# A two-layer expert kernel: the first expert's two weight matrices are split one after the other, on other engines, and three early loads change queues

### What does this kernel compute?

```python
def _L1_cond_ref(input_tensor, expert_idx, Wi, bi, Wo, bo, gamma, beta):
    Wi_b = Wi[expert_idx]          # 256 x 1024 for each sequence
    bi_b = bi[expert_idx]
    Wo_b = Wo[expert_idx]          # 1024 x 256 for each sequence
    bo_b = bo[expert_idx]
    ...
    h = jax.nn.gelu(jnp.einsum('bsh,bhi->bsi', input_tensor, Wi_b) + bi_b[:, None, :], approximate=False)
    o = jnp.einsum('bsi,bih->bsh', h, Wo_b) + bo_b[:, None, :]
    r = o + input_tensor
    ...
```

### What does the change do?

The first expert's matrices are treated one after the other in the way of the later experts: ScalarE rounds, GpSimd negates, and a summing transfer makes the low part; VectorE's two subtractions are gone. The raw load of Wo is asked for once x_t of the second pair has landed. Its rounding is placed in ScalarE's step 1, its negation and its summing transfer behind the issue of expert 1's loads; expert 1's raw Wo is loaded after that sum. The sort constants are loaded from ScalarE's queue, and x of the first two pairs from GpSimd's queue with semaphores of its own.

```diff
         @block.sync
         def _(sp):
             sp.dma_start(ids_i[:], ids).then_inc(s_ids, 16)
-            sp.dma_start(sort_sb[:], sort_c).then_inc(s_sort_c, 16)
             sp.dma_start(small_sb[:], small).then_inc(s_small, 16)
...
-            load(0, 0)
-            load(0, 1)
+            load(0, 0, x_elsewhere=True)
+            load(0, 1, x_elsewhere=True)
             load(0, 2)
             load(0, 3)
...
-            pool.wait_ge(s_sort_c, 16)
-            pool.dma_start(wi_rows(wi_raw[:]), wi_of(slice(0, 1))).then_inc(s_raw_wi, 16)
-            load_gb(slice(0, 1), 0)
-            pool.dma_start(wo_rows(wo_raw[:]), wo_of(slice(0, 1))).then_inc(s_raw_wo, 16)
-
-            pool.wait_ge(s_first_lo, 1)
-            tell(0, s_wi_split)
-            pool.wait_ge(s_first_lo, 2)
-            pool.wait_ge(s_gb, 32)
-            tell(1, s_wo_split)
-
-            pool.wait_ge(s_idx, 2)
-            pool.wait_ge(s_zeroed, 1)
...
+            first = slice(0, 1)
+            pool.wait_ge(s_sort_c, 16)
+            pool.dma_start(wi_rows(wi_raw[:]), wi_of(first)).then_inc(s_raw_wi, 16)
+            load_gb(first, 0)
+
+            pool.wait_ge(s_idx, 1)
+            for n in range(2):
+                load_x(pool, [table(pool, n * PER_PAIR + IN_SEQ + s, NSEQ - 1) for s in range(2)], n, s_x_first[n])
+            pool.wait_ge(s_first_hi, 1)
+            negate(wi_sb, 0, 1)
+            pool.dma_start(place(wi_sb, 0, 1), wi_raw[:], accum_op=ALU.add).then_inc(s_wi_sum, 16)
+            pool.wait_ge(s_xt[1], 32)
+            pool.dma_start(wo_rows(wo_raw[:]), wo_of(first)).then_inc(s_raw_wo, 16)
+            pool.wait_ge(s_wi_sum, 16)
+            tell(0, s_wi_split)
+            pool.wait_ge(s_idx, 2)
+            pool.wait_ge(s_zeroed, 1)
+            pool.wait_ge(s_raw_wo, 16)
+
+
             for r in range(1, NEXP):
                 e = ds(table(pool, r + EXPERT_AT, NEXP - 1), 1)
                 pool.dma_start(wi_rows(wi_raw[:]), wi_of(e)).then_inc(s_raw_wi, 16)
-                pool.dma_start(wo_rows(wo_raw[:]), wo_of(e)).then_inc(s_raw_wo, 16)
+                if r > 1:
+                    pool.dma_start(wo_rows(wo_raw[:]), wo_of(e)).then_inc(s_raw_wo, 16)
...
                 pool.dma_start(wi_rows(place(wi_sb, r, 0)), wi_of(e)).then_inc(s_wi_hi, 16)
                 pool.dma_start(wo_rows(place(wo_sb, r, 0)), wo_of(e)).then_inc(s_wo_hi, 16)
                 load_gb(e, r)
+                if r == 1:
+
+                    pool.wait_ge(s_first_hi, 2)
+                    negate(wo_sb, 0, 2)
+                    pool.dma_start(place(wo_sb, 0, 1), wo_raw[:], accum_op=ALU.add).then_inc(s_wo_sum, 16)
                 pool.wait_ge(s_wi_hi, 16 * r)
-                negate(wi_sb, r, 2 * r - 1)
+                negate(wi_sb, r, 2 * r + 1)
                 pool.wait_ge(s_raw_wi, 16 * (r + 1))
                 pool.dma_start(place(wi_sb, r, 1), wi_raw[:], accum_op=ALU.add).then_inc(s_wi_sum, 16)
+                if r == 1:
+
+                    pool.wait_ge(s_wo_sum, 16)
+                    pool.wait_ge(s_gb, 32)
+                    tell(1, s_wo_split)
+                    pool.dma_start(wo_rows(wo_raw[:]), wo_of(e)).then_inc(s_raw_wo, 16)
                 pool.wait_ge(s_wo_hi, 16 * r)
...
         @block.scalar
         def _(act):
+            act.dma_start(sort_sb[:], sort_c).then_inc(s_sort_c, 16)
...
             first_high(wi_raw, place(wi_sb, 0, 0), s_raw_wi)
-            first_high(wo_raw, place(wo_sb, 0, 0), s_raw_wo)
...
                 domains_high()
+                if t == 1:
+                    first_high(wo_raw, place(wo_sb, 0, 0), s_raw_wo)
...
-            for n, (raw, tile) in enumerate(((wi_raw, wi_sb), (wo_raw, wo_sb))):
-                dve.wait_ge(s_first_hi, n + 1)
-                nc.vector.tensor_tensor(place(tile, 0, 1), raw[:], place(tile, 0, 0), ALU.subtract)\
-                    .then_inc(s_first_lo, 1)
```

More of the change, by code:

```diff
@@ L271, in bass_adapter_moe @@
         s_first_hi = sem("s_first_hi")
-        s_first_lo = sem("s_first_lo")
+        s_x_first = [sem(f"s_x_first{k}") for k in range(2)]
         s_negated = sem("s_negated")
@@ L361, in store, with load_x @@
                           o_sb[SEQ * s:SEQ * s + SEQ, k, :]).then_inc(s_out[k], 16)
+        def load_x(eng, seqs, k, landed):
+            for s in range(2):
+                eng.dma_start(x_sb[SEQ * s:SEQ * s + SEQ, k, :], x[ds(seqs[s], 1)].rearrange("o s d -> (o s) d"))\
+                    .then_inc(landed, 16)
         def iterations(eng, step, first, last, turns):
@@ L380, in _, with load @@
             sp.dma_start(ids_i[:], ids).then_inc(s_ids, 16)
-            sp.dma_start(sort_sb[:], sort_c).then_inc(s_sort_c, 16)
             sp.dma_start(small_sb[:], small).then_inc(s_small, 16)
-            def load(u, k):
+            def load(u, k, x_elsewhere=False):
                 *seqs, dom0, dom1 = neighbours(sp, (u * RING + k) * PER_PAIR + IN_SEQ, [NSEQ - 1] * 2 + [NDT - 1] * 2)
@@ L393, in load @@
                         .then_inc(s_dw[k], 16)
-                for s in range(2):
-                    sp.dma_start(x_sb[SEQ * s:SEQ * s + SEQ, k, :], x[ds(seqs[s], 1)].rearrange("o s d -> (o s) d"))\
-                        .then_inc(s_x[k], 16)
+                if not x_elsewhere:
+                    load_x(sp, seqs, k, s_x[k])
             sp.wait_ge(s_idx, 1)
-            load(0, 0)
-            load(0, 1)
+            load(0, 0, x_elsewhere=True)
+            load(0, 1, x_elsewhere=True)
             load(0, 2)
@@ L469, in _ @@
                 load_gb(e, r)
+                if r == 1:
+                    pool.wait_ge(s_first_hi, 2)
+                    negate(wo_sb, 0, 2)
+                    pool.dma_start(place(wo_sb, 0, 1), wo_raw[:], accum_op=ALU.add).then_inc(s_wo_sum, 16)
                 pool.wait_ge(s_wi_hi, 16 * r)
-                negate(wi_sb, r, 2 * r - 1)
+                negate(wi_sb, r, 2 * r + 1)
                 pool.wait_ge(s_raw_wi, 16 * (r + 1))
                 pool.dma_start(place(wi_sb, r, 1), wi_raw[:], accum_op=ALU.add).then_inc(s_wi_sum, 16)
+                if r == 1:
[3 more added lines that the diff above has]
+                    pool.dma_start(wo_rows(wo_raw[:]), wo_of(e)).then_inc(s_raw_wo, 16)
                 pool.wait_ge(s_wo_hi, 16 * r)
-                negate(wo_sb, r, 2 * r)
+                negate(wo_sb, r, 2 * r + 2)
                 pool.wait_ge(s_raw_wo, 16 * (r + 1))
                 pool.dma_start(place(wo_sb, r, 1), wo_raw[:], accum_op=ALU.add).then_inc(s_wo_sum, 16)
-                pool.wait_ge(s_wi_sum, 16 * r)
+                pool.wait_ge(s_wi_sum, 16 * (r + 1))
                 tell(2 * r, s_wi_split)
-                pool.wait_ge(s_wo_sum, 16 * r)
+                pool.wait_ge(s_wo_sum, 16 * (r + 1))
                 pool.wait_ge(s_gb, 32 * (r + 1))
@@ L738, in step @@
                 if has(t, 1):
-                    wait(dve, s_x[before], (u + (k + RING - 1) // RING) * LOADS)
+                    if t in (1, 2):
+                        dve.wait_ge(s_x_first[before], LOADS)
+                    wait(dve, s_x[before], (u + (k + RING - 1) // RING - (before < 2)) * LOADS)
                     wait(dve, s_up, pair)
```

### What did one profiled run look like?

One profiled execution on the slowest core, in us unless ns is written; L12 is line 12 of the kernel. 1 busy time (PEld: TensorE's weight loads), 2 busy tenths in 40 slices (PEclk: granted clock), 3 DMA queues, 4 the chain that ended last, 5 costly groups with the idle time before them and its releaser, 6 DMA issues.

```text
span 319.8 us, 9498 instructions
## 1 busy us (share of the span) xinstructions
PE 292.7 (92%) x2008; PEld 268.8 (84%) x2009; DVE 256.5 (80%) x953; ACT 226.9 (71%) x692; POOL 75.6 (24%) x100
## 2 busy tenths in 40 slices
PE   0637999999999999999999999999999999999980
PEld 0425899999999999999999999999999999999980
DVE  2578669887988798879888888888888888888965
ACT  2162877777777777777777777777777777777750
POOL 2105240533143323423151506032700000000000
PEclk9999999999999999999999999999999999999997
DMA  4958997999699979997999699979992222200001
GB/s 145 262 144 297 327 255 148 285 361 252 151 307 348 245 161 337 351 225 196 361 312 224 207 355 268 227 225 344 295 221 76 69 65 58 57 16 17 18 18 33
DMA packets 44574, 66.09 MB, mean 207 GB/s; under 512 B 5712, under 2 KB 36176, under 8 KB 42768
## 3 DMA queue, kind: packets, MB, share of 16 engines
q0 software_dynamic: 16320, 48.24, 56.5%
q1 hardware_dynamic: 27872, 17.37, 22.9%
q10 hardware_dynamic: 368, 0.33, 0.4%
HBM read 46.51 MB, written 4.72 MB: 160 GB/s over the span
## 4 chain that ended last, share of the span: by engine, by line
PE 88%; DVE 5%; DMA 3%; issue 1%; SPq 1%; ACT 0%; DVEq 0%
PE ps_wo L912 11%; PE ps_wo L907 11%; PE ps_wo L908 11%; PE ps_wi L882 11%; PE ps_wi L883 10%; PE ps_wi L887 10%; PE ps_ht L924 10%; PE ps_l L968 5%; PE ps_yt L959 3%; PE ps_l L988 3%; DMA xt_sb<-in_x_t 2%; DMA sort_sb<-in_sort_c 1%; PE ps_wo L952 1%; PE ps_wo L953 1%; PE ps_wo L935 1%
## 5 line engine op out<-in xcount | busy, mean ns | idle before, releaser
L539 ACT ACTIVATE ps_ht<-ps_ht,small_sb 128x128 f32<-128x128 f32 x288 | 80.0, 345 | 2.0 <-PE ps_ht L924 1.2
L907 PE MATMUL ps_wo<-wo_sb,ht_hi 128*128 x288 | 72.9, 285 | 0.0
L908 PE MATMUL ps_wo<-wo_sb,ht_hi 128*128 x288 | 72.5, 283 | 0.0
L882 PE MATMUL ps_wi<-wi_sb,yt_hi 128*128 x144 | 63.1, 438 | 0.0
L883 PE MATMUL ps_wi<-wi_sb,yt_hi 128*128 x144 | 57.3, 398 | 0.0
L907 PEld LDWEIGHTS ps_wo<-wo_sb,ht_hi 128*128 128x128 f32 x288 | 54.9, 191 | 1.9 <-issue 0.2
L908 PEld LDWEIGHTS ps_wo<-wo_sb,ht_hi 128*128 128x128 f32 x288 | 54.9, 191 | 0.0
L725 DVE TENSOR_TENSOR ht_lo<-ps_ht,ht_hi 128x512 fp32r<-128x512 f32 x72 | 49.4, 686 | 4.4 <-ACT ht_hi L546 1.3
L524 ACT ACTIVATE yt_hi<-ps_yt 128x256 fp32r<-128x256 f32 x36 | 13.8, 383 | 54.7 <-PE ps_yt L959 54.7
L912 PE MATMUL ps_wo<-wo_sb,ht_lo 128*128 x288 | 46.7, 284 | 0.0
L887 PE MATMUL ps_wi<-wi_sb,yt_lo 128*128 x144 | 44.8, 392 | 0.0
(11 more groups left out here) (140 smaller groups left out, 498.2 us busy)
## 6 DMA issues: line engine op xcount, KB each, us to landing
wi_raw<-in_wi POOLq DMA_DIRECT2D x8, 1024.0 KB, 5.6
wo_raw<-in_wo POOLq DMA_DIRECT2D x8, 1024.0 KB, 8.9
wi_sb<-in_wi POOLq DMA_DIRECT2D x7, 1024.0 KB, 10.8
wo_sb<-in_wo POOLq DMA_DIRECT2D x7, 1024.0 KB, 14.6
wi_sb<-wi_raw POOLq DMA_DIRECT2D x7, 1024.0 KB, 9.0
wo_sb<-wo_raw POOLq DMA_DIRECT2D x7, 1024.0 KB, 9.5
xt_sb<-in_x_t SPq DMA_DIRECT2D x72, 64.0 KB, 5.4
x_sb<-in_x SPq DMA_DIRECT2D x72, 64.0 KB, 6.1
```

The source lines that it names most:

```text
L539: last = nc.scalar.activation(ps_ht[:, n, cols], ps_ht[:, n, cols], ACT.Gelu, bias=bi_sb[:, ds(expert * NIC + (n * CPB + c), 1)])
L882: mm(o, yt_hi[:, rows], wi_sb[:, ds(at + (c * INNER + n * BANK), BANK)], start=(c == 0), stop=False)
L907: mm(o, ht_hi[:, c * P:c * P + P], wo_sb[:, ds(wo_at + c * D, D)], start=False, stop=False)
L908: mm(o, ht_hi[:, c * P:c * P + P], wo_sb[:, ds(wo_at + (WSZ + c * D), D)], start=False, stop=False)
```

### How fast was the old version?

| what | value |
|---|---|
| median of 3 runs | 322.64 us (321.98 to 329.09) |
| the profiled execution's own time | 321.5 us |
| span of its trace | 319.8 us |
| TensorE products busy | 292.7 us (92%) |
| VectorE busy | 256.5 us (80%) |
| ScalarE busy | 226.9 us (71%) |
| GpSimd busy | 75.6 us (24%) |
| share of TensorE in the chain that ended last | 88% |
| GpSimd's DMA queue (software_dynamic) | 48.24 MB, 56.5% of 16 engines' span |

### What did the forecast say?

The prediction took TensorE to bound the kernel, any delay at the start being carried to the end. It added a stall of 8.5 us to 322.6, about 331 us, range 323 to 336.

### Faster or slower?

New time over old: 1.0498, so slower.

The changed kernel takes 339.85 us in the median (337.0 to 344.63 in 10 runs) against 324.81 us for the kernel before in the same comparison (321.98 to 329.97): a ratio of 1.0498, with a 95% interval from 1.0438 to 1.0558. It is 5% slower. The profiled execution took 344.51 us. The ratios leave disturbed executions out, so that one can differ from the ratio of two medians.

What follows compares the result with a forecast made beforehand.

Steps and rivals of the forecast that it cites:

- ScalarE's hold: In ScalarE's queue: held from about 25 us until the second matrix landed near 29 and was rounded near 31.
- The direction: Whole kernel: slower by over 2%, chance 0.58; within 2%, 0.37; faster by over 2%, 0.05.
- The forecast's other side: At the first Wo: queued sum runs beside the loads, lands in time; only the 3.5 us gain is left, about 319 us.
- the size of the stall: TensorE at the first Wo: sum there at about 47 to 48, wanted at 39.24, a stall of about 8.5 us.
- The term that was mis-sized: In GpSimd's queue: a summing transfer takes about 5 us, 4.95 for the one behind expert 1's loads.
- The gain: At the first projection: earlier sort constants and less competition for the first transposed x, some 3.5 us earlier.
- Nothing later to absorb it: After the first Wo: the stall of about 8.5 us is carried to the end of the kernel.

Runs made afterwards that it cites:

- both edits: The changed kernel with the first expert's raw Wo asked for early and its sum asked for ahead of expert 1's loads: 342.15 us, ratio 1.0547.

### Why was the prediction wrong?

The main cause of the loss: GpSimd's queue carries every expert's weights in one line, and the change puts the first expert's two summing transfers, and the waits ahead of them, into that line. The first Wo's sum, behind three loads of expert 1 (experts are counted from 0 in the order of work), is told ready at 51.81 us; TensorE, there at 44.4 (5.3 us late already, after ScalarE's hold for the raw Wo), stands for it, begins its products with Wo 13.0 us later than before and is 15.4 us behind when they are done. The same line makes every later expert late: expert 1's loads begin 8.7 us later, expert 2's 14.4 (70.24 for 55.85). That this lateness alone is enough was shown in the kernel before, with nothing changed but two needless 1 MB loads in that queue: expert 2's Wi came 11.2 us later (91.51 for 80.30), TensorE stood 9.2 us for it, and its lag, that is how far it is behind the kernel before, rose from 0.0 to 12.1 us in that step. With only the first Wi in the new way, and so one sum in the line, the time was not measurably different from before's (ratio 1.001, 0.9946 to 1.0075).

- **The direction** was right: slower, by a stall of TensorE at the first Wo, whose sum stands behind three matrices of expert 1. The forecast's other side, that the queued sum runs beside the loads and is there in time, did not come: the last of the three loads landed at about 44.5 us, the sum 7.3 us after it. With the sum moved ahead of those loads it took 8.9 us from issue to word (35.33 to 44.23), behind them 13.5. The Trainium skill, page DMA: Bandwidth & Descriptors, section "Two DMAs through the same engine are not ordered", says that within one queue of a DMA engine descriptors start in order. The trace agrees: the three loads and the sum landed in the order in which they were asked for, at 38.4, 41.6, 44.5 and 51.7 us.
- **The step that failed is the size of the stall**, forecast at about 8.5 us for a time of 331 us; it is 13.0 us (first product with Wo at 52.20 instead of 39.24). The term that was mis-sized in it is the summing transfer, taken at about 5 us from the distance between the ends of two of them in the kernel before (49.67 and 54.62). The first was still under way when the second was asked for, at 45.75, so that one took 8.9 us from issue to word:

```profile
45.75 0.88 POOL L477 DMA_DIRECT2D wo_sb<-wo_raw  x1 [0.31 <-POOL wo_sb L455]
```

- **How that went on:** in the changed kernel the first Wi's sum took 8.7 us (17.72 to 26.39), where the forecast had 5.5; the raw Wo behind it landed at 31.35 instead of near 29, and expert 1's loads began at 32.63 instead of about 30. From there the forecast had 13.3 us for three loads and 4.95 for a sum, the trace 11.8 and 7.3. In part luck hid the error: the loads were 1.5 us shorter than forecast, and the first sum was asked for 1.8 us earlier. Even by its own terms the forecast should have said 48.3 us, not 47 to 48.
- **A term was missing**, put at nothing without a reason: what TensorE does right after the stall. The granted clock is 0.50 from 52 to 58 us, the lower of its two levels (1.2 GHz), after a wait of 7.5 us, and the step's products with Wo took 5.3 us instead of 2.9. That is 2.4 us, and 13.0 + 2.4 makes the lag of 15.4. The stretch (the clock is the column after the engines' busy times):

```profile
52.00:58.00 6.00, 5.80 (x27) 5.81 (x28) 0.00 (x0) 0.00 (x0) 2.85 (x2) 0.50 1.01 235
```

- **The gain** was forecast at 3.5 us at the first projection. In the trace it is 5.7 (13.14 instead of 18.84 us), and none of it is left at the end, because TensorE is the one who waits for weights later. Most of it comes, as the forecast said, from the second matrix no longer travelling beside the first x: at the first up-projection, the adapter's last product, the changed kernel is 5.3 us ahead, and with the raw Wo loaded early again only 1.3. Of the queue changes by themselves 1.2 to 1.5 us showed in the first 16 pairs of a trace, and their time was not measurably different (ratio 1.0044, 0.9991 to 1.0098).
- **ScalarE's hold** in step 1 (9.4 us until the raw Wo landed) was seen ahead and counted as part of the way to the sum. With the raw Wo loaded early the hold was gone, and the lag was still 12.8 us.
- **"Nothing later to absorb it"** was right but looked only at TensorE. The forecast never asked what the delay of the line does to the later experts. That would have shown the second place: expert 1 has two pairs, so expert 2's Wi is wanted at 82.50 us and was told at 80.30. With both placements mended (sum ahead, raw Wo early) TensorE was 0.3 us behind just ahead of that second place and 11.6 us just past it.

The 15.4 us of the start agree with the lowest runs of both kernels (337.0 and 321.98, 15.0 us apart).

### What carries over to other kernels?

A queue that feeds the weights of all stages in order is a resource like an engine: before adding work to it, find for each later stage how long its data had been ready when it was asked for, as the smallest of these margins (here 2.2 us), and not the first wait, is what the queue can give. Here every placement that removed the wait at the first Wo moved it to the next place whose margin was used up. What helped was to take work out of the line: with one sum in it instead of two, the change for Wi alone came out at before's time. A summing transfer that frees another engine was a cost here, because its queue was the scarcer of the two.

### What did the runs show that was not expected?

**The clock after a wait.** Granted clock (the column after the engines' busy times) in stretches after waits for weights, in the kernel with both edits and in that with the change for Wi alone:

```profile
91.80:98.00 6.20, 6.17 (x23) 5.36 (x24) 1.55 (x6) 4.15 (x14) 0.09 (x1) 0.62 0.72 156
```
```profile
88.00:92.00 4.00, 4.00 (x30) 3.74 (x29) 3.10 (x10) 3.32 (x11) 0.35 (x2) 1.00 0.50 131
```

After the wait of 8.9 us the clock was 0.62 in the mean and the lag grew by 11.3 us, 2.4 more than the wait. After the wait of 2.8 us it was 1.00, and the lag grew by 3.0. The length of a wait alone does not tell what follows: the changed kernel's 9.2 us ahead of its first product with Wi were followed by a granted clock of 1.00 (33.8 to 37.8 us). The first products with Wi started 0.43 us apart there all the same, as they did at that place in the kernel before, and 0.23 apart later, so that this column and the pace of the products do not always agree.

**Pauses at the loop's turns.** In the profiled execution of the changed kernel the lag grows from 15.4 to 23.0 us between the 12th pair and the 29th, in jumps of 0.6 to 2.1 us about every fourth pair, once a turn, at the first product of a step; the waits of TensorE list 4.5 us of them as "issue", at L957. The profiled execution of the kernel before has none, and the queue changes alone show 3.5 us of such waits, so they come without the new treatment of the weights too. Every timed run of the sum moved ahead (344.73 to 348.59), of both edits together (339.56 to 344.71) and of the line made late (340.34 to 343.64) is at least 5 us longer than the fastest run of the kernel before beside it and the lag at the tenth pair explain, while the fastest runs of the changed kernel and of the raw Wo early are not. So the ratios of those three kernels are the lag and the pauses together. Why some executions and kernels have more of them was not tried, and stays open. The Trainium skill, page Runtime: NRT & Kernel Launch, section "Instruction fetch mechanics", says that a taken branch out of the fetched window forces a fetch before execution goes on. No run here shows what ended these waits.
